# Masks of the first phase: half of each compare moved from VectorE to ScalarE

**Profiler page.** The page is one execution under the profiler, slowest core; times in us unless marked ns, Lnnn a source line. Parts: engine busy times, 40 slices in busy tenths (PEclk is TensorE's granted clock), DMA queues, the critical chain, the costliest instruction groups (busy, mean ns, idle before and its releaser), DMA issues.

```text
span 5274.9 us, 85019 instructions
## 1 busy us (share of the span) xinstructions
PE 4487.3 (85%) x24436; PEld 3423.3 (65%) x24436; DVE 3598.6 (68%) x8328; ACT 608.3 (12%) x1592; POOL 3493.5 (66%) x3477
## 2 busy tenths in 40 slices
PE   6888888888888888499888998889798888888886
PEld 6777777777777777366556665566565666556654
DVE  6667666666666666377666777667577777777776
ACT  1111112111111111000000000000100000000000
POOL 7777777777777777277656666564277766566650
PEclk9955556555556555699989998999799999999998
DMA  5887888788888888776656666666576666666663
GB/s 158 225 254 219 265 221 252 229 260 231 244 241 245 246 238 244 253 206 188 189 156 169 181 176 176 169 167 198 165 197 178 176 184 181 177 169 186 179 178 89
DMA packets 725545, 1062.46 MB, mean 201 GB/s; under 512 B 322417, under 2 KB 620082, under 8 KB 710434
## 3 DMA queue, kind: packets, MB, share of 16 engines
q1 hardware_dynamic: 614338, 889.31, 52.1%
q0 software_dynamic: 110944, 170.63, 17.5%
HBM read 818.08 MB, written 241.51 MB: 201 GB/s over the span
## 4 chain that ended last, share of the span: by engine, by line
PE 43%; DVE 6%; issue 6%; DMA 1%; POOL 1%; ACT 1%; DVEq 0%; SPq 0%; ACTq 0%; POOLq 0%
PE b_ps L1539 30%; PE b_ps L1556 6%; PE b_ps L1601 2%; PE b_ps L1420 1%; PE b_ps L1405 1%; DVE b_ring L2172 1%; POOL b_ring L1365 1%; PE b_ps L1546 1%; DVE b_acc L2162 1%; DVE b_node_new L2049 1%; DMA b_a_sb<-b_a_tab 0%; PE b_ps L1610 0%; PE b_ps L1398 0%; DVE b_x_run L2205 0%; DVE b_t L2092 0%
## 5 line engine op out<-in xcount | busy, mean ns | idle before, releaser
L1539 PE MATMUL b_ps<-b_a_sb,b_m_sb 128*96 128x512 bf16 x8232 | 1982.3, 397 | 234.3 <-DVE b_acc L2157 170.7
L1365 POOL DMA_INDIRECT b_ring<-b_m_tab,b_src_idx x1568 | 1533.1, 978 | 691.9 <-issue 552.7
L1345 POOL DMA_INDIRECT b_ring<-x_rows,b_src_idx x1563 | 1641.0, 1050 | 478.4 <-issue 475.8
L1539 PEld LDWEIGHTS b_ps<-b_a_sb,b_m_sb 128*96 128x96 bf16 x8232 | 1041.3, 129 | 992.1 <-DVE b_acc L2157 177.2
L2162 DVE TENSOR_TENSOR b_acc<-b_ps,b_acc 96x512 f32<-96x512 f32 x1316 | 901.0, 685 | 460.4 <-PE b_ps L1539 424.1
L1445 PE MATMUL b_ps<-b_w2a_sb,b_hT 97*128 97x96 f32 x3126 | 728.2, 405 | 307.4 <-DVE b_ring L2019 209.4
L1445 PEld LDWEIGHTS b_ps<-b_w2a_sb,b_hT 97*128 97x128 f32 x3126 | 658.0, 308 | 479.0 <-DVE b_ring L2019 225.4
L1456 PE MATMUL b_ps<-b_ring,b_hot 128*128 128x96 f32 x3126 | 697.5, 394 | 0.3 <-DVE b_ring L2019 0.3
L1456 PEld LDWEIGHTS b_ps<-b_ring,b_hot 128*128 128x128 f32 x3126 | 658.4, 307 | 0.4 <-DVE b_ring L2019 0.4
L1375 POOL DMA_INDIRECT b_x_ring<-b_m_tab,b_x_idx x336 | 318.0, 947 | 493.7 <-issue 335.0
L2172 DVE SCALAR_TENSOR_TENSOR b_ring<-b_ring,b_keep_b 128x96 f32<-128x96 f32 x1456 | 460.3, 316 | 66.9 <-DVE b_held L2188 18.1
(11 more groups left out here) (177 smaller groups left out, 3510.3 us busy)
## 6 DMA issues: line engine op xcount, KB each, us to landing
b_a_sb<-b_a_tab SPq DMA_DIRECT2D x532, 640.0 KB
b_low_bc<-b_low_tab SPq DMA_DIRECT2D x56, 3136.0 KB
b_a_tab<-b_a_new SPq DMA_DIRECT2D x56, 3136.0 KB
b_ea_sb<-b_ea SPq DMA_DIRECT2D x112, 256.0 KB
b_ring<-b_m_tab,b_src_idx POOLq DMA_INDIRECT x1568
b_ring<-x_rows,b_src_idx POOLq DMA_INDIRECT x1563
b_x_rows_in<-b_xrel_tab SPq DMA_DIRECT2D x28, 577.5 KB, 4.9
b_agg<-b_agg_tab SPq DMA_DIRECT2D x42, 336.0 KB
```

What stands on the lines that cost most here:

```text
L1345: pool.indirect_dma_start(ring[:, s, t, :], None, x_rows, bass.IndirectOffsetOnAxis(src_idx[:, s, t:t + 1], 0)).then_inc(gathered0[s][t // ...
L1365: pool.indirect_dma_start(ring[:, u, t, :], None, m_tab[ph - 1], bass.IndirectOffsetOnAxis(src_idx[:, u, t:t + 1], 0)).then_inc(gathered1[ ...
L1539: mm = nc.tensor.matmul(ps_cell[cell_bank(cell)][0:D, :].rearrange("p (s n) -> p s n", s=ND), m3_sb[:, j, part3, :], a_sb[:, c % ABUF, :, ...
```

**Starting point.**

| what | before |
|---|---|
| median of 3 runs | 5263.48 us |
| the profiled execution, its span | 5276.75 us, 5274.9 us |
| busy over the span | PE 85%, PEld 65%, DVE 68%, ACT 12%, POOL 66% |
| stretch 100 to 2080 us (first phase) | 1980.00 us: PE busy 1676.52, DVE 1300.80, ACT 361.71, POOL 1534.76, granted PE clock 0.60, DMA share 0.82 |
| stretch 2200 to 5200 us (later phases) | 3000.00 us: PE busy 2644.83, DVE 2145.32, ACT 216.82, POOL 1851.16, granted PE clock 0.92, DMA share 0.64 |
| gathers of the first phase (POOL) | 1563, 1641.0 us busy, 478.4 us idle before them |
| mask compares (DVE) | 112, 207.6 us busy, mean 1855 ns; 198.0 us idle before them, for the load of `low_bc` |

**Computes.**

```python
# layer 0, edge-conditioned sum
h = relu(edge_attr @ W1.T + b1)            # edge_attr: (200000, 17)
w = h @ W2.T + b2
agg = segment_sum(w * x[src], dst)
x = layernorm(x + relu(x @ Ws.T + bs + agg @ Wn.T + bn))
# layer 1, two rounds of
m = relu(h @ Wp + bp)
agg = segment_max(m[src], dst)             # 0 where a node has no edge
h = l2norm(h @ Ws + agg @ Wn + b)          # relu before the first l2norm
# x = layernorm(x + h)
```

**Change tried.** ScalarE takes the second half of each mask (columns 6272 to 12543) in the first phase. An equality of small integers is made of two activations: |code - own number| in place in `low_bc`, then relu(1 - that) into `a_new`. Each is done in two quarters of 3136 columns, so there are four pieces, and one piece follows each relu of the hidden layer in the odd batches. VectorE keeps the first half. The store of a mask and the next load of `low_bc` wait for both engines.

```diff
@@ sync: store_masks, spread_low
-                sp.wait_ge(a_made, d + 1)
+                for h in range(2):
+                    sp.wait_ge(a_made[h], d + 1)
...
@@ scalar
+            def mask(d, piece):
+
+                quarter = CELLS * P // 2
+                part = slice(CELLS * P + piece % 2 * quarter, CELLS * P + (piece % 2 + 1) * quarter)
+                if piece == 0:
+                    act.wait_ge(low_loaded, d * 16 + 16)
+                    if not is_int(d, 0):
+                        act.wait_ge(a_stored, d * 16)
+                if piece < 2:
+                    nc.scalar.activation(low_bc[:, part], low_bc[:, part], ACT.Abs, bias=minus_low[:, 0:1]).then_inc(distance_ready, 1)
+                    return
+                act.wait_ge(distance_ready, d * 2 + (piece - 1))
+                last = nc.scalar.activation(a_new[:, part], low_bc[:, part], ACT.Relu, bias=one_col[:, 0:1], scale=-1.0)
+                if piece == 3:
+                    last.then_inc(a_made[1], 1)
...
                 if not last:
-                    for g in range(b_groups(b + 1)):
-                        relu(b + 1, g)
+                    for g in range(B_NG):
+                        if g < b_groups(b + 1):
+                            relu(b + 1, g)
+                        if k % 2 and not is_int(d, 0):
+                            mask(d - 1, g)
                 if later and k == K_FIRST:
                     first_root(J - 1)
                 copy_rows(b, k % 2)
+                if last:
+                    for g in range(B_NG):
+                        mask(d - 1, g)
                 if k % 2:
                     copy_places(d, k // 2 % 2)
...
             def tail():
                 if ph:
                     x_rows(BT - 1)
+                else:
+                    for g in range(B_NG):
+                        mask(NX - 1, g)
...
@@ vector
+        v.tensor_scalar(minus_low[:, :], row_f[:, :], -1.0, -1.0, ALU.mult, ALU.add)
...
-        def mask(d, h):
-
-            half = slice(h * CELLS * P, (h + 1) * CELLS * P)
-            if h == 0:
-                dve.wait_ge(low_loaded, d * 16 + 16)
-                if not is_int(d, 0):
-                    dve.wait_ge(a_stored, d * 16)
-            last = v.tensor_scalar(a_new[:, half], low_bc[:, half], low_row[:, 0:1], None, ALU.is_equal)
-            if h == 1:
-                last.then_inc(a_made, 1)
+        def mask(d):
+
+            half = slice(0, CELLS * P)
+            dve.wait_ge(low_loaded, d * 16 + 16)
+            if not is_int(d, 0):
+                dve.wait_ge(a_stored, d * 16)
+            v.tensor_scalar(a_new[:, half], low_bc[:, half], low_row[:, 0:1], None, ALU.is_equal).then_inc(a_made[0], 1)
...
                 elif not is_int(d, 0):
-                    mask(d - 1, 0)
+                    mask(d - 1)
                 if b_groups(b) == B_NG:
                     message(J, k, b, 3)
-                if k % 2 and not is_int(d, 0):
-                    mask(d - 1, 1)
```

More of the change, by code:

```diff
@@ L913, in build_by_batch @@
     low_row = sb("low_row", [P, 1])
+    minus_low = sb("minus_low", [P, 1])
+    one_col = sb("one_col", [P, 1])
     hot = sb("hot", [P, 2, BG, P])
@@ L1050, in build_by_batch @@
                                                         sem("b_low_copied"))
-    low_stored, low_loaded, a_made, a_stored = sem("b_low_stored"), sem("b_low_loaded"), sem("b_a_made"), sem("b_a_stored")
+    low_stored, low_loaded, a_made, a_stored = sem("b_low_stored"), sem("b_low_loaded"), sem2("b_a_made"), sem("b_a_stored")
+    distance_ready = sem("b_distance_ready")
     places_ready, comp_ready, comp_copied, xidx_ready, x_stored = (sem("b_places_ready"), sem("b_comp_ready"), sem("b_comp_copied"),
@@ L1183, in spread_low @@
                 if not is_int(d, 0):
-                    sp.wait_ge(a_made, d)
+                    for h in range(2):
+                        sp.wait_ge(a_made[h], d)
                 sp.wait_ge(low_stored, d * 16 + 16)
@@ L1868, in vector_program @@
         v.memset(zero_col[:, :], 0.0)
+        v.memset(one_col[:, :], 1.0)
         v.memset(nodeT[D:D1, :], 1.0)
@@ L2295, in tail @@
                     full_places(NX - 1, (NX - 1) % 2)
-                    mask(NX - 1, 0)
-                    mask(NX - 1, 1)
+                    mask(NX - 1)
                     node_first(BNC - 1)
```

**Outcome.** Change in run time: +2.1%.

The changed kernel takes 5373.33 us (median of 4 runs, 5371.43 to 5405.16), the kernel before 5266.41 us (median of 4 runs, 5257.49 to 5284.85): ratio 1.0212, 95% interval 1.0172 to 1.0252. The kernel became slower; whether by more than 2%, the interval leaves open. The profiled execution of the changed kernel took 5405.16 us with a span of 5403.4 us, 128.5 us above the span of before; it is the longest of the four.

A forecast was written before the change was run, and what follows sets the result against it. GpSimd was taken to bound the first phase at 37.9 us a pair, then TensorE's loop at 36.9 to 37.9 us: 45 us gained, some 5 us given back by the last mask, hence 5223 us, range 5180 to 5310 us.

The forecast's parts named there:

- half of them away gives 75 us: First phase, GpSimd's gathers: one compare of each pair gone saves 56 times 1.34 us, so a pair could take 36.6 us.
- A piece costs 2.4 to 2.8 us: ScalarE in the first phase: estimate for one piece of 3136 columns, four at 10 to 11 us a pair.
- the upper forecast of 37.9 us: First phase, TensorE's loop: upper end of the 36.9 to 37.9 us forecast for a pair of batches.
- TensorE's loop is 33.9 us without its wait for VectorE: First phase, a pair of batches: TensorE's loop once its 3.9 us wait for VectorE is gone.
- late relus and late places: First phase, ScalarE's work behind the pieces: lengthens TensorE's loop by 3 to 4 us a pair, to 36.9 to 37.9 us.
- gain of 45 us: First phase: TensorE's loop takes over from GpSimd and leaves about 0.8 us a pair, 45 us in all.
- The last mask, now longer, costs 5 us of the gain: End of the first phase: the longer last mask gives some 5 us of the gain back.
- A slower kernel, with a pair of 39.3 us and 5340 us: First phase, strongest way to a slower kernel: a pair takes 39.3 us, the kernel 5340 us; chance of slower 0.23.
- the two causes named for it: ScalarE in the first phase: pieces cost 3.3 us, or ScalarE, waiting for the mask load, holds the relus back.
- The later phases stayed as forecast: Phases behind the first: the prediction said that they stay, with no change in time.

**Why the prediction was wrong.**

Forecast was 5223 us with a range of 5180 to 5310 us; the change made the kernel 107 us slower, 5373.33 against 5266.41 us. The main cause of the measured outcome: ScalarE runs in order, and each mask puts four activations of 2.90 us ahead of relus and copies that TensorE and VectorE wait for, so that TensorE's loop takes 40.0 us for a pair of batches (28 gathers) where GpSimd had paced it at 37.9 us. With the same activations moved into ScalarE's waits the kernel took 5225.52 us, 0.9916 of the kernel before. All per-pair figures are from the stretch 400 to 1900 us.

1. **GpSimd is the limit of the first phase and the compares of VectorE hold it up; half of them away gives 75 us. Right in the mechanism.** The gathers lost 75.5 us of busy time in the changed kernel. With the second half of the compare left out and nothing put in its place, they lost 65.9 us, the phase's last gather started 65.9 us earlier, and the kernel took 5203.38 us against 5278.55 us, 75.2 us less; that this last figure meets the forecast so closely is in part luck. A gather of 0.94 us takes about 2.3 us where a compare runs beside it. The Trainium skill, "SBUF — State Buffer", section "SBUF: two separate sides", says that VectorE in a two-port mode and GpSimd exclude each other from a shared port pair for a whole instruction, while TensorE and ScalarE wait for nobody. The traces agree in that such a gather ends 0.12 us behind the compare (1157.85 and 1157.73 us in the kernel before), while gathers beside a piece on ScalarE take 0.94 us. They differ from the page in who gives way: it says that the one that starts first keeps the pair, and this gather had started 0.31 us ahead of the compare, which still took its usual 1.85 us.

2. **A piece costs 2.4 to 2.8 us. Too low.** It takes 2.90 us. The estimate came from copies of 96 and 128 columns, which have no bias operand. The relus of the kernel before do have one; they took 0.68 us for 512 columns and 0.47 us for 256, and a straight line through them gives an estimate of 2.8 us. The Trainium skill, "ScalarE: Activation LUTs", section "What ACT_TABLE_LOAD costs", gives about 280 ns and 0.833 ns a column for an activation with a pointer bias; by it 3136 columns are an estimate of 2892 ns, and the traces show 2892 to 2910 ns. The error makes the fourth relu 0.3 to 1.5 us later a pair. Added in full to the upper forecast of 37.9 us, it gives at most 39.4 us, less than the measured 40.0 us.

3. **TensorE's loop is 33.9 us without its wait for VectorE, and late relus and late places lengthen it by 3 to 4 us, to 36.9 to 37.9 us a pair. This is the step that failed.** The loop took 40.0 us, 6.1 us on top of the 33.9 us. Three terms make it up. The waits for relus alone rose from 1.8 to 5.65 us a pair, 3.9 us, as much as I had given to relus and places together. The wait for VectorE's messages, which I had put at nothing, stayed at 1.35 us. VectorE's wait for the copied places, which come ahead of a message, rose from 107.4 to 480.7 us in the phase; in one odd batch they were copied 2.2 us after TensorE had them ready, and TensorE then stood 1.98 us for the message behind them. And TensorE is busy 32.6 us for the same matmuls that took 32.0 us, at a granted clock of 0.55 instead of 0.56. That is 39.6 us of the 40.0 us. The work of the four pieces, 11.6 us, sits wholly in one batch of the pair, between two things that TensorE waits for. The forecast's gain of 45 us from this step was also high by its own range: it took 0.8 us a pair, where the middle of 36.9 to 37.9 us leaves 0.5 us.

   Late relus are not the only such path. With all four relus ahead of the pieces the waits for relus went back to those of before, and the kernel still took 5421.74 us, 143 us more than the kernel before: rows and places come late, and TensorE's matmuls took longer too (34.7 us a pair, at a granted clock of 0.52). Moving two of the four pieces behind those copies gave 135 us back. The late rows and the late places were not tested apart, and why the clock fell with some orders of the pieces stays open.

4. **The last mask, now longer, costs 5 us of the gain at the end of the phase. Right in size, but the larger part of the end was missing.** The last mask is made on ScalarE in 11.4 us, and from TensorE's last carry matmul to the second phase's first gather it is 4 us longer than before. What the forecast put at nothing is the ring: its four slots let GpSimd run ahead, so a slower consumer doesn't show at once. In the changed kernel GpSimd waited 155.2 us, and the last gather started 84.3 us later; but TensorE was then 61 us behind it instead of 19 us, and these 42 us fall due at the end of the phase. The second phase's first gather started 130.1 us later in the profiled execution, and nothing was lost behind it.

5. **A slower kernel, with a pair of 39.3 us and 5340 us, had a chance of 0.23.** The direction and nearly the size of its pair were met (40.0 us), but by neither of the two causes named for it: a piece takes 2.90 us and not 3.3 us, and ScalarE waited only 30.4 us in the whole phase for the mask load. The later phases stayed as forecast.

What the move can bring has a test as well. With two pieces between the relus and the copies and two behind the copies, or behind the node group's copy where one follows, the kernel took 5225.52 us; without that last exception 5282.18 us; with all four behind the copies 5539.76 us, as the copies of turned sums and nodes then made TensorE wait 138.6 us each. I had foreseen 5190 to 5215 us for that last one, having overlooked those two copies.

That 5225.52 us is close to the forecast of 5223 us is no merit of the forecast, which was made for another order of the pieces. Some of the gain stays out even at the best place: it is 48 us, against 75 us without the work. Between the two profiled executions, 28.7 us apart, the traces show where. The last gather starts 3.2 us later, so GpSimd still paces the phase. The rest is at its end: TensorE's last carry matmul is 42 us behind the last gather instead of 22 us, and the last mask on ScalarE adds 7 us; 2 us come back in the later phases. TensorE is busy 33.3 us a pair there at a granted clock of 0.53, against 31.8 us at 0.57 with half of the compare left out, so its loop has less room to keep up with GpSimd.

**What to carry to other kernels.**

An engine that is 12% busy over the span isn't free: the price of work put on it is what stands behind that work in its order and who waits for it, so list each later instruction of the body, the rare ones at the start of the next body too, and fit the pieces into waits that the trace shows to be as long. Where a ring decouples producer and consumer, compute both loops for themselves and take the longer one; the ring hides the difference up to its depth and hands it back when the phase ends. Read TensorE's busy time and granted clock again for each order of the work: the same matmuls took 32.0 to 34.7 us a pair in these kernels. For a VectorE compare that slows GpSimd's gathers, count GpSimd's lost time beside it as part of its cost.

**What the hardware showed that I had not expected.**

The abs and relu of 3136 bf16 columns took 2.90 us each, 0.92 ns a column with the fixed part, and two in a row 5.7 us. The compare on VectorE does 6272 columns in 1.86 us; the same half mask is 11.6 us of ScalarE. Its true price on VectorE is 1.86 us and another 1.35 us of GpSimd (75.5 us over 56 compares), and the first part was free here, as VectorE isn't the limit of the phase.

The granted clock of the profiled executions between 400 and 1900 us differed with the order of ScalarE's pieces, though TensorE's matmuls were the same: 0.56 in the kernel before, 0.55 in the changed one, 0.52 with all relus ahead of the pieces, 0.53 with the pieces in the waits. A matmul took 182, 185, 197 and 192 ns on average. Only with all relus ahead of the pieces is the clock of all runs, 0.764 to 0.769 over the span, apart from that of the kernel before, 0.781 to 0.807; for the others it may be chance.
